# Expert 1's weight load held back to the last group's second activation, and its splits moved in between expert 0's activations

### Which function is being tuned?

```
x = hidden_states.reshape(n, d)                         # n = 3968 tokens, d = 192
scores = sigmoid(x @ gate_weight.T)                     # 16 experts
topk_score, topk_ids = top_k(scores.T, capacity)        # capacity = 496 tokens for each expert
xg = x[topk_ids]
gate = silu(einsum('ecd,efd->ecf', xg, Wg)); up = einsum('ecd,efd->ecf', xg, Wu)
out = einsum('ecf,edf->ecd', gate * up, Wd) * topk_score[..., None]
y = zeros((n, d)).at[topk_ids.reshape(-1)].add(out.reshape(-1, d))
shared = (silu(x @ Ws_g.T) * (x @ Ws_u.T)) @ Ws_d.T
return y + shared
```

### Which lines change?

The queue of SyncE waits for the second activation of the last shared group (group 7) before it issues the load of expert 1's in-weights. The two casts of these weights on ScalarE leave their place before expert 0 and go in before its third and its fourth silu. On VectorE, the first two pieces of the subtraction leave their place before expert 0 and go in before its third product; pieces 2 and 3 go behind its third and fourth product and third remainder; the first down piece goes behind the fifth product. The other experts keep their order.

```diff
@@ SyncE
                 load_down(e)
 
+            sp.wait_ge(sh_act, FC_SH * IDS_GROUP + 2)
+            apart(sp)
             next_in(1)
             for g in range(IDS_GROUP, GROUPS):
                 store_base(g, g % 2)
@@ ScalarE, expert(e, p, first, last)
                     split_high(e + 1, 1 - p, 1)
+                if first:
+                    split_high(e + 1, 1 - p, 0)
                 expert_silu(e, 2)
+                if first:
+                    split_high(e + 1, 1 - p, 1)
                 expert_silu(e, 3)
                 act_high(e, p, 2)
@@ ScalarE, ahead of expert 0
             x_high(0, 0)
-            split_high(1, 1, 0)
-            split_high(1, 1, 1)
@@ VectorE, ahead of expert 0
             shared_out(7, 1, 1)
-            split_low(1, 1, 0)
-            split_low(1, 1, 1)
             for piece in range(IN_PIECES, IN_PIECES + DOWN_PIECES):
                 split_low(0, 0, piece)
@@ VectorE, expert(e, p, first, last)
                 def weights(piece):
-                    if not last and not (first and piece < 2):
+                    if not last:
                         split_low(e + 1, 1 - p, piece)
@@
                 weights(1)
+                if first:
+                    expert_act(e, 2)
+                    expert_act(e, 3)
+                    act_low(e, p, 2)
                 rows_out(2)
                 weights(2)
                 rows_out(3)
                 weights(3)
-                expert_act(e, 2)
-                expert_act(e, 3)
-                act_low(e, p, 2)
-                weights(4)
+                if not first:
+                    expert_act(e, 2)
+                    expert_act(e, 3)
+                    act_low(e, p, 2)
+                    weights(4)
                 if not last:
                     x_low(e + 1, 1 - p)
                 act_low(e, p, 3)
                 expert_act(e, 4)
+                if first:
+                    weights(4)
                 weights(5)
```

### What did one profiled run look like?

How to read it: one execution, slowest core, us unless ns; L and a number is a source line. 1 busy time by engine, 2 the same in 40 slices (tenths; PEclk the granted TensorE clock), 3 DMA queues, 4 the chain that set the end, 5 groups by cost and what they waited for, 6 DMA issues and landing times.

```text
span 864.2 us, 16104 instructions
## 1 busy us (share of the span) xinstructions
PE 830.3 (96%) x4994; PEld 640.1 (74%) x4994; DVE 646.0 (75%) x1377; ACT 414.8 (48%) x1196; POOL 472.5 (55%) x389
## 2 busy tenths in 40 slices
PE   8899999999999999999999979999999999999993
PEld 6566666666666666656565758888888888888883
DVE  4878888888888888827777347778777888888852
ACT  2556666666666666531101235555555555555530
POOL 3656666666666666600000322677776777767754
PEclk9999999999999999999999989999999999999997
DMA  4621111111111111000101165666666666666422
GB/s 100 153 56 46 46 47 46 46 47 46 47 46 46 46 47 28 12 14 22 33 18 36 32 143 122 138 138 138 139 141 146 144 147 145 146 144 144 88 28 22
DMA packets 70671, 68.60 MB, mean 79 GB/s; under 512 B 34318, under 2 KB 58639, under 8 KB 70608
## 3 DMA queue, kind: packets, MB, share of 16 engines
q1 hardware_dynamic: 29442, 54.82, 23.0%
q0 software_dynamic: 40960, 12.99, 10.8%
q10 hardware_dynamic: 206, 0.01, 0.0%
HBM read 55.08 MB, written 12.44 MB: 78 GB/s over the span
## 4 chain that ended last, share of the span: by engine, by line
PE 88%; DVE 3%; DMA 2%; issue 2%; ACT 2%; POOL 1%; SPq 1%; POOLq 0%; DVEq 0%; ACTq 0%
PE bank L1281 59%; PE bank L1611 8%; PE bank L1404 7%; PE bank L1613 4%; PE bank L1412 3%; PE bank L1565 1%; DMA raw_in<-in_w_rem 1%; PE bank L1287 1%; PE bank L1341 1%; ACT oT L732 1%; DMA xp_in<-in_xp 1%; PE bank L1420 1%; PE bank L1553 1%; PE bank L1373 1%; POOL out_h L625 0%
## 5 line engine op out<-in xcount | busy, mean ns | idle before, releaser
L625 POOL DMA_INDIRECT out_h<-base,idx_s x64 | 141.8, 2216 | 78.5 <-DVE base L1211 47.5
L795 ACT ACTIVATE silu<-bank 128x496 f32<-128x496 f32 x96 | 56.1, 585 | 131.1 <-PE bank L1281 130.5
L1219 DVE TENSOR_TENSOR act_sh<-silu,bank 128x496 f32<-128x496 f32 x96 | 64.3, 670 | 61.5 <-PE bank L1281 51.6
L1611 PE MATMUL bank<-w_down,act_hi 128*124 128x384 f32 x360 | 102.9, 356 | 0.0
L1281 PE MATMUL bank<-ks,qT 128*64 128x372 f32 (+3 forms) x512 | 94.4, 488 | 2.0 <-issue 1.8
L535 POOL TENSOR_TENSOR ks<-kT,mix_in 64x1488 f32<-64x1488 f32 x32 | 85.3, 2667 | 16.4 <-ACT kT L705 16.2
L1613 PE MATMUL bank<-w_down,act_lo 128*124 128x192 f32 x360 | 90.3, 251 | 0.0
L606 POOL DMA_INDIRECT xg<-rows_scratch,idx_g x56 | 73.4, 1311 | 29.4 <-issue 26.9
L1281 PE MATMUL bank<-x_hi,w_hi 128*128 128x496 f32 x192 | 76.2, 397 | 1.9 <-DVE act_sh L1219 1.9
L1281 PE MATMUL bank<-x_hi,w_lo 128*128 128x496 f32 x192 | 75.0, 391 | 0.0
L1281 PE MATMUL bank<-x_rem,w_hi 128*128 128x496 f32 x192 | 74.7, 389 | 0.0
(11 more groups left out here) (174 smaller groups left out, 1893.0 us busy)
## 6 DMA issues: line engine op xcount, KB each, us to landing
raw_in<-in_w_main SPq DMA_DIRECT2D x16, 768.0 KB, 5.6
raw_in<-in_w_rem SPq DMA_DIRECT2D x32, 384.0 KB, 7.4
raw_down<-in_wd SPq DMA_DIRECT2D x16, 576.0 KB, 4.9
xT_in<-in_xT SPq DMA_DIRECT2D x32, 186.0 KB, 2.5
xp_in<-in_xp SPq DMA_DIRECT2D x32, 186.0 KB
rows_scratch<-row SPq DMA_DIRECT2D x32, 100.8 KB
out_h<-base SPq DMA_DIRECT2D x8, 372.0 KB
out_h<-base,idx_s POOLq DMA_INDIRECT x64, 6.9
```

Source lines behind the costliest of these rows:

```text
L625: pool.indirect_dma_start(out=out_rows, out_offset=bass.IndirectOffsetOnAxis(ap=idx_s[p][:, j:j + 1].bitcast(U32), axis=0), in_=yo[p][:, j ...
L1219: dve.tensor_tensor(act_full[f % 2], silu[f % 2][:], ps_u[f % 2][:, 0:CAP], ALU.mult).then_inc(act_ready, 1)
L1611: nc.tensor.matmul(ps_y[j % 2][0:SLOTS, 0:2 * C], act_hi[p][:, f, slots], w_down[p][:, f].rearrange("p a c -> p (a c)"), start=(f == 0), s ...
```

### What were the times without the change?

| what | value |
|---|---|
| median of 3 runs | 866.22 us (864.69 to 870.28) |
| profiled execution, its own time | 866.01 us |
| its span | 864.2 us |
| TensorE matmul busy | 830.3 us, 96% |
| VectorE busy | 646.0 us, 75% |
| ScalarE busy | 414.8 us, 48% |
| VectorE product of an expert (L1219), mean | 670 ns, 96 of them |
| VectorE remainder of an activation (L1226), mean | 673 ns, 96 of them |
| VectorE remainder of a weight piece (L1151), mean | 951 ns, 64 of them |
| ScalarE silu (L795) and cast (L802), mean | 585 ns and 601 ns |
| TensorE expert product (L1281, 496 columns), mean | 386 to 397 ns, overlapping |

### What was expected?

TensorE, busy for 96% of the span, was taken to set the pace. Terms 2.8 + 1.7 + 1.9 + 1.7 - 1.6 - 0.7 gave 5.8 us, so 860.4 us, between 857.0 and 865.0 us 8 times in 10.

### What happened to the run time?

Run time stayed within half a per cent, down by 0.39%.

The changed kernel takes 863.1 us (median of 20 runs, 860.3 to 865.8) against 865.9 us for the kernel before (20 runs of it beside these). The ratio is 0.9961, 95% interval 0.9948 to 0.9975: about 3.4 us, or 0.4%, faster. The forecast was 5.8 us. The profiled execution of the changed kernel has a span of 861.3 us (864.2 before).

A forecast was written before the change was run, and what follows sets the result against it.

The forecast's parts named there:

- the other terms: The forecast's summed gains and losses around expert 0: 2.8 + 1.7 + 1.9 + 1.7 - 1.6 - 0.7 = 5.8 us.
- The wait for expert 0's gathered rows (3.3 us) goes: Before expert 0: its last gather lands about 3 us sooner, so 2.8 us of TensorE's 3.3 us wait go.
- Issuing expert 1's load 3.1 us later does not make it late: Load starts 3.1 us later, near 495.6; the feared opposite was landing after 514 us, giving about 869 us.
- The wait for expert 0's first activation product (1.9 us) goes: In expert 0: splits moved behind VectorE's first product, which comes some 2 us before TensorE asks; 1.9 us gained.
- The clock, 1.7 us behind each stop: Around TensorE's two stops at expert 0: half-speed clock loses about 1.7 us each, and both losses go.
- VectorE's crowded expert 0, 1.6 us lost before expert 1: VectorE has about 14 us beside about 14.5 us of matmuls; late fifth product makes expert 1's first matmul wait 1.6 us.
- ScalarE may meet expert 1's load before it has landed, 0.7 us: In expert 0: ScalarE, working in order, may reach expert 1's load before it has landed, costing 0.7 us.
- Everything later is bound by TensorE and keeps the gain: After the passage into expert 0 and expert 1's start: TensorE sets the pace, so the 5.8 us gain stays.

### Why was the prediction right in direction and too large in size?

The forecast was 860.4 us (857.0 to 865.0), 5.8 us faster; 863.1 us and a ratio of 0.9961 came out, 3.4 us faster. The direction was right, mainly for the reasons given; one term of 3.67 us was left out. That the time still came out so near owes something to luck, as the other terms came out 1.05 us larger than forecast.

**The main cause.** Before, ScalarE and VectorE stood for expert 1's in-weights ahead of expert 0's first activation. The change takes that wait off TensorE's path, so that expert 1 begins 6.85 us sooner. But it also splits expert 1's last weight piece later against expert 1's start. The load of expert 2 into the same raw buffer waits for that split. It lands late, and 3.67 us of the gain are given back inside expert 1. With expert 2's load cut to a quarter of its columns (that expert is then computed with other weights), the changed kernel took 858.5 us and expert 1's start to the turn of expert 2's rows 15.84 us, in place of 19.47 us. The same cut in the kernel before left it at 865.8 us against 865.7 us.

**Both halves are needed.** The load of expert 1 held back alone gave 866.8 us, ratio 1.002 (0.9996 to 1.0044); the new order of the splits alone 863.8 us, ratio 0.9992 (0.9972 to 1.0012); neither is a gain clear of noise, and the two together are. In the traces the new order alone began expert 1 3.93 us sooner than before, and holding the load back in that order 2.92 us sooner again, while TensorE's wait for expert 0's gathered rows was 3.0 us in the one profile and 0 in the other.

**The wait for expert 0's gathered rows (3.3 us) goes: held in this trace.** It was 0 in the changed kernel's profile. But it differs between executions: with expert 1's full load issued early it was 3.3, 3.0 and 0 us in three profiles, with that load held back 1.6, 1.1, 0 and 0 us in four. The gather that landed last for expert 0 took 10.3 us in the kernel before and 7.1 us in the changed one, but also 7.0 us in one of the profiles with the load issued early. How much of the wait the held-back load takes away stays open.

**Why the held-back load pays nothing in the old order.** There expert 1's start hangs on the landing of expert 1's load, not on expert 0's rows. In two profiles of the old order, the same code up to there, expert 0 began 9.66 and 5.41 us after the first down product of the last shared group, and expert 1 28.05 and 28.20 us after it. With expert 1's load cut to a quarter of its columns in the old order and nothing else changed, expert 1 began at 20.83 us and the kernel took 859.2 us.

**Issuing expert 1's load 3.1 us later does not make it late: held.** It landed 9.7 to 10.6 us behind the first down product of the last shared group in four profiles where it was held back, and 10.1 to 10.5 us behind it in three where it was not. The 16 DMA engines were busy for 57% and 68% of the two stretches around it in the kernel before. The Trainium skill, in DMA: Bandwidth & Descriptors, section Queues, rings and completion order, says that an engine takes turns between the queues that have work, a packet at a time. By that rule the gathers and the load stretch each other. No run here shows single packets; the equal landing is in line with it.

**The wait for expert 0's first activation product (1.9 us) goes: held.** It went with the slow clock behind it. The product was forecast some 2 us ahead of TensorE; it ended at 507.51 + 0.67 = 508.18, 0.8 us ahead of the matmul at 508.94, the one that had waited for it before the change. From expert 0's first matmul to expert 1's first took 18.39 us before and 15.72 us after.

**The clock, 1.7 us behind each stop: right in size, not certain.** Before, matmuls of 496 columns started every 0.41 us behind the second stop, at half clock (1.2 GHz), and every 0.22 us at full clock (2.4 GHz). The Trainium skill, in TensorE: Matmul & The Clock Gate, section Wait — 56ns, not 53.3ns?, gives columns over 1.2 GHz at the lower level, which is 0.413 us here, and the trace agrees. At the upper level it gives columns over 2.4 GHz plus 2.5 ns, 0.209 us, where the trace has 0.22 us, and that is what counts. With the new order of the splits alone, TensorE waited 3.0 us for the gathered rows and 2.2 us in expert 1, and the granted clock stayed full after both. Behind the 1.8 us wait in the changed kernel it fell: seven matmuls, from 533.79 to 536.32 us, started 0.41 to 0.46 us apart. Whether a stop costs the clock as well is not settled by its length: 1.7 us of wait inside expert 0, in the run that split all four pieces together, left it full.

**VectorE's crowded expert 0, 1.6 us lost before expert 1: near.** TensorE was idle for 0.96 us there, and its lead over the kernel before fell by 1.35 us over that stretch, from 8.20 us at the turn of expert 1's rows to 6.85 us.

**ScalarE may meet expert 1's load before it has landed, 0.7 us: did not happen.** The load had landed at 509.1 us (its last transfer was issued at 497.25 and took 11.8 us), and the cast ran without a wait at 510.43 us.

**"Everything later is bound by TensorE and keeps the gain": this step failed.** It held for the kernel as it was, where the issue of expert 2's load had a margin of 7.6 us to expert 1's start. The change uses up that margin from both ends. Expert 1 starts 6.85 us sooner, while the issue of expert 2's load comes only 1.7 us sooner, since the last two pieces of the split stand behind two products and a remainder. With 2.4 us left, ScalarE waited 2.2 us for the load, VectorE for ScalarE, and TensorE 1.8 us for a bank that VectorE had not emptied; then came the slow clock. The forecast put this at nothing; it cost 3.67 us. With the four pieces of expert 1's weights split together, ahead of expert 0's third product, the load was issued 2.2 us sooner and landed 0.8 us sooner, expert 1 began 0.7 us later, TensorE's wait was 0.3 us, and the kernel took 859.8 us, near the 860.4 us of the forecast. With the new order alone, where expert 0's rows had come late, the wait was there too (2.2 us), with the same 2.4 us of margin: the order makes it, not the early rows.

The other terms come to 6.85 us in the trace against the 5.8 us that were forecast; 0.7 us of the difference is the wait for expert 1's load that did not happen.

### What carries over to other kernels?

When work is moved behind other work, ask what its end releases: here the split of one expert's weights frees the buffer that the next expert's load fills, and the time from that load's issue to the point where ScalarE first wants it fell from 13.6 us (519.36 to 532.96) to 8.6 us (517.67 to 528.42 - 2.19 = 526.23), while the load took 11.8 and 10.8 us to land. Compare the two one round further on, where the old profile shows no wait. Counted to expert 1's first matmul, margins of 7.6 and 6.1 us left ScalarE no wait for the full load, 5.3 us a wait of 0.7 us, and 2.4 us waits of 2.2 and 2.6 us. And of two waits in a row, removing the one that the later work does not hang on brings nothing by itself: with the load held back alone, 2.65 us gained at the first were all but lost at the second.

### What did the runs show of the hardware that was not expected?

- The same code can show another wait in another execution. The kernel before waited 3.3 us for gathered rows and 1.9 us for a product in one profile; the same code up to that point, in the kernel with only expert 2's load shortened, waited 0 and 6.2 us. Expert 1 began within 0.15 us of the same point, and expert 1's load had landed at 10.5 and 10.2 us.
- A load issued 3.25 us later, behind expert 0's four gathers, landed at the same time (10.1 against 10.5 us after the first down product of the last shared group). Cut to a quarter of its columns it had landed by 504.06 - 499.24 = 4.8 us.
- The mean granted clock of whole executions of the kernel before went from 0.982 to 0.996 and its time from 871.2 to some 862 us. Over the 37 executions beside the experiments the two have a correlation of -0.86; what makes one execution's clock lower than another's is not shown.
- The length of a stop did not tell whether the clock falls behind it. It fell behind waits of TensorE of 1.8, 1.9, 3.3, 4.4 and 6.2 us, and stayed full behind others of 1.1, 1.6, 1.7, 2.2 and 3.0 us (mean granted clock of the 10 us around each: 0.67 to 0.83, and 1.00).
